# Two transformer layers on one core: matmuls on zeros at 32 steps instead of 13, and ones laid by DMA and narrow memsets

## The diff under test

The table of matmuls on zeros gets new counts, and 19 more steps, most of them in the attention stage; the sum goes from 828 to 1186. The ones in Ks were four memsets of 32 partitions by 4096 elements; they become one row per tile, copied by four DMAs from a row of ones (the former zerof tile), and the first score step waits for them. The two memsets of whole vaug tiles become memsets of the ninth columns and of the 32 columns that follow each half. rest_of_constants no longer waits for the normalization of the second chunk.

```diff
--- before.py
+++ after.py
@@ -76,9 +76,13 @@
 
 
 WARM = {
-    ("turn", "A", 0, 0): 86, ("logit", 0, 0): 20, ("mix", 0, 0): 179, ("turn", "B", 0, 0): 137, ("turn", "B", 0, 1): 54,
-    ("fp4_turn", 1): 36, ("hq", 0, 0): 82, ("hq", 0, 2): 21, ("turn", "C", 0, 0): 59, ("hq", 0, 4): 42,
-    ("max", 0, 0): 24, ("max_rows", 0): 67, ("score", 0, 0): 21,
+    ("turn", "A", 0, 0): 82, ("logit", 0, 0): 17, ("mix", 0, 0): 169, ("turn", "B", 0, 0): 133, ("turn", "B", 0, 1): 54,
+    ("fp4_turn", 1): 38, ("hq", 0, 0): 80, ("hq", 0, 2): 25, ("turn", "C", 0, 0): 57, ("ckv", 0, 0): 11,
+    ("hq", 0, 4): 46, ("max", 0, 0): 25, ("max_rows", 0): 60, ("score", 0, 0): 27, ("ops", 3): 13, ("max_rows", 4): 25,
+    ("score", 4, 0): 33, ("max_rows", 5): 31, ("score", 5, 0): 19, ("weigh", 5, 0): 13, ("score", 5, 24): 15,
+    ("ops", 5): 13, ("max_rows", 6): 17, ("max", 12, 0): 12, ("max_rows", 12): 34, ("max_rows", 13): 49,
+    ("score", 13, 0): 16, ("ops", 14): 13, ("max_rows", 15): 18, ("weigh", 15, 0): 12, ("hidden", 0, 4): 16,
+    ("hidden", 1, 0): 13,
 }
 
 
@@ -343,6 +347,7 @@
         vaug = [sb(f"vaug{b}", [P, TB * NH * VS + 32]) for b in range(B)]
         mx = [sb(f"mx{i}", [P, GH, TH]) for i in range(2)]
         my = [sb(f"my{i}", [P, GH, TH]) for i in range(2)]
+        ones16 = zerof[0:1, :].bitcast(F16)
         negm = [sb(f"negm{i}", [GH * TH, P], F16) for i in range(2)]
         oT = [sb(f"oT{i}", [P, BANK]) for i in range(2)]
         rden = sb("rden", [P, TH, GH])
@@ -379,7 +384,7 @@
 
         n_load = {"x0": 1, "x1": 1, "x2": 1, "mixer": 8, "fp4": 5, "att": 8, "tern": 2}
         s_load = {n: sem("load_" + n) for n in n_load}
-        s_ident, s_ones, s_pad = map(sem, ("ident", "ones", "pad"))
+        s_ident, s_ones, s_row, s_pad = map(sem, ("ident", "ones", "row", "pad"))
 
         s_stats, s_rstd, s_norm, s_xn, s_xnT, s_xT = (
             [[sem(f"{name}{b}_{c}") for c in C] for b in range(B)] for name in ("stats", "rstd", "norm", "xn", "xnT", "xT"))
@@ -490,6 +495,9 @@
                     sp.dma_start(slot[3 * ROPE:KR, c, :, :], src).then_inc(s_slot[g][c], 16)
 
             sp.wait_ge(s_ones, 1)
+            for g in range(G):
+                sp.dma_start(Ks[g][KR:KR + 1, :, :, :].rearrange("p c h (n q) -> p (c h n) q", q=2 * P),
+                             ones16[:, None, :].broadcast_to((1, 4 * GH, 2 * P))).then_inc(s_row, 16)
             for b in range(B):
                 if b == 1:
 
@@ -528,10 +536,14 @@
                                         pattern=[[-1, P]], channel_multiplier=1)
                 link(nc.gpsimd.affine_select(out=mask_qk[:], in_=zerob[:], compare_op=ALU.is_ge, fill=MASKED, base=0,
                                              pattern=[[-1, P]], channel_multiplier=1))
-                for g in range(G):
-                    link(nc.gpsimd.memset(Ks[g][96:P, :, :, :], 1.0))
+                pool.wait_ge(s_ident, 1)
+                nc.gpsimd.memset(ones16, 1.0)
                 for b in range(B):
-                    ins = nc.gpsimd.memset(vaug[b][:], 1.0)
+                    ins = nc.gpsimd.memset(vaug[b][:, 0:TB * NH * VS].rearrange("p (n c) -> p n c", c=VS)[:, :, HD:VS], 1.0)
+                link(ins)
+                for b in range(B):
+                    for first in (TH * NH * VS, TB * NH * VS):
+                        ins = nc.gpsimd.memset(vaug[b][:, first:first + 32], 1.0)
                 ins.then_inc(s_ones, 1)
 
             def stats(stage, b, c):
@@ -544,7 +556,6 @@
 
             def turn(stage, b, c):
                 if (stage, b, c) == ("A", 0, 1):
-                    pool.wait_ge(s_norm[0][1], seq("A") + 1)
                     rest_of_constants()
 
             def rms_of(b, c):
@@ -1232,6 +1243,8 @@
                 b, h2, g = UNITS[u]
                 p, heads = SCORES[h2][n]
                 kt, q0, w = PIECES[h2][p]
+                if (u, n) == (0, 0):
+                    pe.wait_ge(s_row, 16 * G)
                 if n == 0:
                     pe.wait_ge(s_mrow[u % 2], 16 * (u // 2 + 1))
                 dst = claim(BANKS["score", u, n], s_exp, before(NS, u) + n + 1)
```

## The computation

```python
x = x + _L0_attn_ref(_layernorm(x), ...)   # conv, gated scan over time, gate by silu(z), projection
x = x + _L0_ffn_ref(_layernorm(x), ...)    # gate/up/down, operands quantized to FP4 in blocks of 16
x = x + _L1_attn_ref(_layernorm(x), ...)   # causal attention, 16 heads of 8, shared rotary part of 32
x = x + _L1_ffn_ref(_layernorm(x), ...)    # ternary weights, exact gelu
```

```python
scores = (einsum('bqhd,bkhd->bhqk', q, k) + einsum('bqr,bkr->bqk', q_rope, k_rope)[:, None]) / scale
scores = where(causal, -inf, scores)
attn = einsum('bhqk,bkhd->bqhd', softmax(scores, axis=-1), v)
```

## Where the time went without the edit

| | |
|---|---|
| median of 3 runs | 500.99 us (499.74 to 502.01) |
| profiled execution | 501.04 us, span 499.3 us |
| mean granted TensorE clock | 0.971 of full speed |
| TensorE matmuls busy | 441.8 us (88%), 3481 of them |
| VectorE busy | 402.9 us (81%) |
| ScalarE busy | 257.6 us (52%) |
| GpSimd busy | 116.0 us (23%) |
| chain that ended last | TensorE 44%, VectorE 36%, issue 10% |

### One profiled run, no edit

One profiled execution on the slowest core, in us unless ns is written; L12 is line 12 of the kernel. 1 busy time (PEld: TensorE's weight loads), 2 busy tenths in 40 slices (PEclk: granted clock), 3 DMA queues, 4 the chain that ended last, 5 costly groups with the idle time before them and its releaser, 6 DMA issues.

```text
span 499.3 us, 9567 instructions
## 1 busy us (share of the span) xinstructions
PE 441.8 (88%) x3481; PEld 250.9 (50%) x3481; DVE 402.9 (81%) x836; ACT 257.6 (52%) x550; POOL 116.0 (23%) x151
## 2 busy tenths in 40 slices
PE   8977788889999968879889999999969799989996
PEld 7477767477454413433443435653432433352674
DVE  3796987798989998999999899896887788661363
ACT  2700122214779255137236587557648277749864
POOL 5912112011521143113210113332102002210230
PEclk9997999899999989989989999999999899999999
DMA  5300000186017701000002733005820000000002
GB/s 149 93 2 1 3 0 1 53 187 143 3 52 160 171 0 43 0 2 1 2 0 63 161 80 74 8 2 126 193 64 1 2 1 0 2 2 0 22 2 63
DMA packets 30349, 24.13 MB, mean 48 GB/s; under 512 B 4832, under 2 KB 30048, under 8 KB 30304
## 3 DMA queue, kind: packets, MB, share of 16 engines
q1 hardware_dynamic: 29792, 23.46, 19.6%
q10 hardware_dynamic: 512, 0.07, 0.1%
HBM read 6.67 MB, written 4.19 MB: 22 GB/s over the span
## 4 chain that ended last, share of the span: by engine, by line
PE 44%; DVE 36%; issue 10%; ACT 3%; POOL 3%; DMA 2%; SPq 1%; ACTq 0%; DVEq 0%; POOLq 0%
PE bank L1067 39%; DVE mx L985 8%; DVE my L985 5%; PE bank L1083 4%; DVE xn L820 2%; DVE qa L889 2%; DVE qr L895 2%; DVE bmax L885 1%; DVE xc L858 1%; DVE bst L811 1%; DVE qm L893 1%; DMA Qs<-negm 1%; DVE qr L897 1%; DVE bscale L886 1%; DVE qm L892 1%
## 5 line engine op out<-in xcount | busy, mean ns | idle before, releaser
L727 ACT ACTIVATE probs<-bank 128x512 f32<-128x512 f32 (+1 forms) x304 | 152.7, 599 | 53.6 <-PE bank L1067 52.4
L985 DVE TENSOR_REDUCE mx<-bank 128x1 f32<-128x512 f32 (+3 forms) x216 | 129.7, 660 | 17.3 <-PE bank L1067 16.6
L1067 PE MATMUL bank<-Ks,Qs 120*128 120x512 f16 (+3 forms) x384 | 97.4, 335 | 5.2 <-DVE mx L985 2.3
L1067 PE MATMUL bank<-Qs,Ks 121*128 121x512 f16 (+3 forms) x384 | 87.5, 338 | 6.8 <-DMA Qs<-negm 5.1
L1067 PE MATMUL bank<-probs,vaug 128*32 128x512 f32 (+3 forms) x768 | 81.0, 499 | 4.3 <-POOL probs L599 3.4
L599 POOL TENSOR_SCALAR_AFFINE_SELECT probs<-probs 128x512 f32<-128x512 f32 x64 | 42.7, 670 | 169.5 <-ACT probs L727 169.4
L1067 PEld LDWEIGHTS bank<-Qs,Ks 121*128 121x128 f16 x384 | 31.6, 99 | 73.5 <-ACT probs L727 20.8
L1067 PEld LDWEIGHTS bank<-Ks,Qs 120*128 120x128 f16 x384 | 37.0, 99 | 43.8 <-DVE mx L985 11.8
L1067 PE MATMUL bank<-zerob 128*128 128x128 bf16 x828 | 50.3, 223 | 1.8 <-POOL ident L514 1.8
L985 DVE TENSOR_REDUCE my<-bank 128x1 f32<-128x384 f32 (+3 forms) x88 | 49.7, 631 | 2.3 <-PE bank L1067 2.0
L1067 PEld LDWEIGHTS bank<-zerob 128*128 128x128 bf16 x828 | 49.1, 100 | 4.1 <-POOL ident L514 1.8
(11 more groups left out here) (162 smaller groups left out, 632.5 us busy)
## 6 DMA issues: line engine op xcount, KB each, us to landing
Qs<-rsplit SPq DMA_DIRECT2D x48, 128.0 KB
Ks<-rsplit SPq DMA_DIRECT2D x48, 128.0 KB
split_scratch<-split SPq DMA_DIRECT2D x24, 128.0 KB, 2.4
Qs<-split_scratch SPq DMA_DIRECT2D x16, 96.0 KB
Ks<-split_scratch SPq DMA_DIRECT2D x16, 96.0 KB
out_dram<-x SPq DMA_DIRECT2D x4, 256.0 KB, 2.3
x<-L_attn_x_dram SPq DMA_DIRECT2D x2, 256.0 KB, 3.1
cossin<-rotary_dram SPq DMA_DIRECT2D x1, 512.0 KB, 3.3
```

The costliest lines, as they stand in the source:

```text
L727: nc.scalar.activation(probs[k % 2][:, h0:h0 + nh, 0:w], src, ACT.Exp, scale=SCALE).then_inc(s_exp, 1)
L985: nc.vector.tensor_reduce(dst, src, AX, ALU.max).then_inc(s_mx, 1)
L1067: return nc.tensor.matmul(o, l, r, start=start, stop=stop)
```

## On the chip

About level: a run takes 0.44% less time than it did.

| | before | after |
|---|---|---|
| median of 22 runs each | 501.10 us (499.04 to 503.89) | 498.57 us (497.30 to 501.53) |
| ratio after / before | | 0.9956, 95% interval 0.9938 to 0.9973 |
| span of the profiled execution | 499.3 us | 496.6 us |
| mean granted TensorE clock in it | 0.971 | 0.993 |
| TensorE matmuls busy | 441.8 us | 455.1 us |

The kernel is faster by 0.44% (0.27% to 0.62%), some 2.2 us (2.5 us by the medians).

A forecast was written before the change was run, and what follows sets the result against it. It took VectorE, held behind GpSimd's memsets, to set the pace near the start, and TensorE's lowered clock to delay the late path. -2.2 + 0.5 - 2.5 - 0.5 + 1.0 = -3.7 us gave 497.2 us, between 491.5 and 502.

The forecast's parts named there:

- GpSimd's memsets: Near the start, VectorE's bscale stood behind memsets of Ks; four small DMAs and narrow vaug memsets take about 2.2 us off.
- constants that start earlier: Near the start, GpSimd's constants no longer wait for the second normalization and may delay it: up to 0.5 us back.
- TensorE's clock in and ahead of the late attention stage: Zeros keep the clock near 387.5 to 400 us, 2.5 us off; low stretches near 180, 220, 255 us, 0.5 off.
- the added zeros: 358 more matmuls on zeros, 21.8 us mostly in idle time, but TensorE runs in order: 1 us back.
- the case held likeliest: Whole kernel faster by over 0.5%, chance 0.66; within 0.5% had 0.21, slower 0.13.
- the 34 that it counted: Matmuls on zeros ahead of the transpose of the maxima: about 2 us inside the 3.67 us gap, may keep the clock.
- the chain's share of TensorE for the whole 19 us: Late attention stage: the chain of waits gives the path to TensorE for 19 us, so low clock there delays it.
- six slow products: After the transpose of the maxima, six products of 512 columns took 2.77 us at low clock; about 1.4 us lost.

## Review

### Why the prediction was right in sum, and where its terms were wrong

The forecast was 497.2 us, from five terms: 2.2 us off for GpSimd's memsets, 0.5 back for constants that start earlier, 2.5 and 0.5 off for TensorE's clock in and ahead of the late attention stage, and 1.0 back for the added zeros. (3.7 us off 500.99 would be 497.3.) Measured were 498.57 us and a ratio of 0.9956 (0.9938 to 0.9973), about 2.2 us. That lay in the range, though the case held likeliest, faster by over 0.5%, is not what the ratio says (0.44%, with 0.5% inside the interval). One of its two large terms was the cause; the other did not show in the times. That the sum came near is in part luck: the memsets were worth more than it said and the clock less.

**The main cause: GpSimd's memsets held VectorE, and no longer do.** A kernel with the ones laid the new way and the zeros as before (the ones alone, in what follows) ran at a ratio of 0.9924 (0.9903 to 0.9944), 0.76% or some 3.8 us faster; one with the new zeros alone at 1.0019 (1.0000 to 1.0038). When the former got 14.2 us of memsets back, on rows that the loads overwrite or nobody reads, the ratio was 0.9991 (0.9970 to 1.0012). bscale, a short VectorE instruction of the first FP4 quantization, took 2.69 us before, to the end of a memset, and 0.18 us after; with those memsets it took 2.37 us again, to the end of a memset. So the hold on VectorE is the cause. The DMAs of the ones stayed in that kernel, and the trace shows nobody on the path who waited for the ones. That kernel also had GpSimd's wait for the second normalization back; the wait alone, put back in the changed kernel, took the ratio from 0.9956 to 0.9978 (0.9957 to 0.9999), within the intervals, so a small share of the wait is not excluded.

The Trainium skill, "SBUF — State Buffer", section "SBUF: two separate sides", says that GpSimd and a VectorE operation in a two-port mode take a shared pair of ports as an exclusive lock for a whole instruction, and that a VectorE operation with two SBUF inputs collides only with a GpSimd operation that reads SBUF. The traces agree on who is held, and which mode bscale runs in they do not show: the conv instructions, with two tensor inputs, took 1.28 us beside memsets and without them, where bscale, with one, stood for 2.7 us; and beside a GpSimd product, which reads, a quantization step with two tensor inputs (qr) took 1.62 us in place of 0.89.

**This term was put too small.** The forecast took 2.2 us, from the start of VectorE's pair of instructions on the scan's gate, held at 27.63 us, to 25.4, when ScalarE could deliver it. The path from the first conv instruction to drive, the product that feeds the scan, shrank by 3.3 us (13.41 us before, 13.42 with the new zeros alone; 10.09 after, 10.10 with the ones alone). What was missed is that the pair of gates itself was held: 1.40 us before, because the second fell beside GpSimd's product for the same quantization at 27.80 us; after, each takes 0.42 or 0.43 us.

**The constants that start earlier were rightly sized, 0.4 us.** The second normalization (xn) took 1.50 us in place of 1.12. In the profiled execution the conv starts 1.67 us later, and it was tempting to lay all of it on this: with the wait put back xn took 1.11 us, the clock fell all the same, and the ratio was 0.9978 (0.9957 to 0.9999), no better. Over eight profiled executions the start of conv goes with the clock and not with the wait: 17.32 and 17.36 us (clock 0.88 and 0.87 from 12.5 to 25 us), 15.97 and 16.31 (1.00) without the wait; 17.32 (0.77), 15.65, 15.58 and 16.26 (1.00) with it. What sets which of the two an execution gets was not found.

**The step that failed is the clock of the attention stage, 2.5 + 0.5 us.** It said that 6 us at the lower level near 395 us hold 3 us of delay on the path, and that zeros would win 2.5 of it. The zeros did what was said of them (49 of them stand there, not the 34 that it counted): they filled the gap ahead of the transpose of the maxima (3.67 us idle became 0.95), and the clock stayed at 1.00. But the stretch behind that transpose gained less. From it to the first product of probs and vaug TensorE took 6.68 us before (from 396.65) and 5.46 after (from 395.65). These products, before and then after:

```profile
403.33 1.06 PE L1067 MATMUL bank<-probs,vaug 128*32 128x512 f32 x8
```

```profile
401.11 1.07 PE L1078 MATMUL bank<-probs,vaug 128*32 128x512 f32 x8
```

That is 1.22 us, half of the term. The step took the chain's share of TensorE for the whole 19 us. Part of it was not TensorE's, as its timeline with the ones alone shows, where the clock was low for part of the time:

```profile
393.50 0.28 PE L1236 MATMUL bank<-ident,mx 128*16 128x128 f32 x1 [3.68 <-DVE mx L997]
393.62 1.76 PE L1074 MATMUL bank<-Ks,Qs 120*128 120x512 f16 x6
395.81 1.03 PE L1074 MATMUL bank<-Qs,Ks 121*128 121x512 f16 x2 [0.44 <-DMA Qs<-negm]
```

Behind the transpose stands the DMA of the maxima, for which TensorE waits anyway. The first product that needs them starts 2.31 us behind the transpose here, 2.32 in the changed kernel and 2.73 in the kernel before: its six slow products, for which the forecast counted 1.4 us, cost 0.4.

And the 1.2 us do not show in the times: with the 18 late places of zeros added to the ones alone the clock of all runs rose from 0.974-0.976 to 0.989-1.000, and the ratio went from 0.9924 (0.9903 to 0.9944) to 0.9932 (0.9904 to 0.9961). A gain of 1 us would fit into these intervals, one of 2.5 would not. Whether the gain is given back elsewhere, and where, stays open.

**The cost of the zeros, 1 us, was of about the right size, but not for the reason given.** The reason was that TensorE, which works in order, gets 358 more matmuls. The 362 at the late places show no cost. What costs is the new counts at the early steps, which are 4 matmuls fewer in all: the ones with these early counts alone took 499.40 us, ratio 0.9974 (0.9950 to 0.9998), and with the old ones 496.81 us, 0.9924 (0.9903 to 0.9944). With the late zeros in both the step is from 0.9932 to 0.9956, whose intervals overlap; all changed counts together cost 0.19% (0.00 to 0.38) on the kernel before. Where the early counts cost was not shown. With the new zeros alone the product before the second norm ran at a clock of 0.64 from 37.5 to 50 us (0.76 before), 169 zeros in place of 179 ending ahead of it, and VectorE lost 1.3 us there; but the changed kernel, with the same 169, lost 0.1 us there, and the profiled execution of the kernel with the early counts alone was still 3.8 us ahead of the kernel before at 350 us, that of the ones alone 3.1.

### What to carry to other kernels

Ask of every long GpSimd instruction what VectorE does beside it: a 3.5 us memset that nobody waits for still holds a short one-input VectorE instruction until it ends, and the sign here is one instruction with a maximum of fourteen times its median (2.69 us against 0.19). Lay constants narrow, by DMA, or where VectorE is idle. Before filling TensorE's gaps to hold its clock, look behind the gap: where a DMA or VectorE ends the next wait, a faster clock wins only what lies past that wait. Give counts that are changed a run of their own: 4 matmuls fewer at the early steps went with 2.6 us more. And before a loss in one trace is laid on a part of the change, look whether a kernel without that part has it too.

### What the runs showed that was not expected

The mean granted clock and the time hardly go together in this kernel: the ones alone took 496.81 us at 0.974 to 0.976 and, with late zeros, 497.68 us at 0.989 to 1.000. And one issue of a slot load on the DMA queue took 1.98 us where its neighbours took 0.60 (at 273.5 us of the changed kernel's profiled execution); with the ones alone there was none there, but three such issues took 2.75 us in place of 1.9 at 343 us. One execution's rows can therefore hold over 1 us that another's do not, so a difference of 0.5% between two traces is to be read from timed runs first.
